# One batch's second query projection moved ahead of the other batch's norm, with new tables of where side work goes

### What does this kernel compute?

```python
x = x + L0_xattn(norm(x), ctx)      # q = norm(x) Wq + bq; softmax(q k^T / 32) ctx
x = x + L0_attn(norm(x))            # linear attention: 64 heads of 4, cumulative sums over the rows
x = x + L0_ffn(norm(x))             # 3 cycles of: 4-layer gate network, then x += gate * twist(x)
x = x + L1_xattn(norm(x), ctx)      # q = norm(x) Wq + bq; softmax(q k^T / 16) ctx, then Wv
x = x + L1_attn(norm(x))            # 16 heads of rank 64
x = x + L1_ffn(norm(x))             # attention over the 2 batches, then 8 experts with capacity
```

### Which lines change?

It does five things. (1) `("y", 0)` comes ahead of `("a", 1)` in `NORMS`, on POOL too. (2) New tables: batch 0's side work takes 38, 36 and 38 pieces (PE, ACT, DVE) of `attend(0)` where it took 30, 31 and 30, and `BETWEEN` has 9, 11 and 16 letters where it had 26, 23 and 25. (3) `between` drains batch 0's generator only; what is left of `linear_attention(1)` becomes the head of `attend(1)`'s side work. The filling matmuls fall from 101 to 7. (4) In `project`, the two halves of the query projection go to two PSUM banks and are released one by one, and the key bias product comes behind the projection by the key weight. (5) The first transposes of exponentials in `attend(1)` wait for the statistics of `("f", 1)`, the norm of `feed_forward(1)`, because `linear_attention(1)` still uses their PSUM banks.

```diff
-NORMS = [("x", 0), ("x", 1), ("a", 0), ("f", 0), ("a", 1), ("y", 0), ("f", 1), ("y", 1), ("l", 0), ("l", 1), ("m", 0),
+NORMS = [("x", 0), ("x", 1), ("a", 0), ("f", 0), ("y", 0), ("a", 1), ("f", 1), ("y", 1), ("l", 0), ("l", 1), ("m", 0),
...
-            (66, 67, 68, 69, 69, 72, 73, 76, 77, 81, 87, 89, 89, 92, 93, 95, 97, 100, 102, 103, 104, 105, 105, 110, 114,
-             120, 121, 122, 123, 127,),
...
+            (63, 63, 69, 71, 71, 73, 73, 75, 79, 79, 80, 81, 82, 82, 82, 86, 87, 89, 91, 92, 93, 96, 97, 99, 101,
+             102, 103, 103, 105, 106, 110, 111, 111, 113, 117, 120, 120, 120,),
...
 BETWEEN = (
-    "ayayayaaayyayaaayayayyayya",
...
+    "ayyaayaay",
...
-FILL_BETWEEN = {0: 8, 3: 6, 11: 52, 12: 6, 13: 16, 20: 13}
+FILL_BETWEEN = {2: 3, 4: 4}
...
         next(side0 if which == "y" else attention1, None)
-    for _ in chain(side0, attention1):
+    for _ in side0:
         pass
...
                 for e in range(DC):
                     for c in range(DC):
-                        mm = pe.matmul(ps[:, b1, e * SEQ:(e + 1) * SEQ], wx[:, 0, c, e * P:(e + 1) * P], xnT[:, c, :],
+                        mm = pe.matmul(ps[:, (b1, b0)[e], 0:SEQ], wx[:, 0, c, e * P:(e + 1) * P], xnT[:, c, :],
                                        start=(c == 0), stop=(c == DC - 1))
-                mm.then_inc(s("px_q"), 1)
-                yield
-                pe.wait_ge(s("qT"), k + 1)
+                    mm.then_inc(s("px_q"), 1)
+                yield
+                for e in range(DC):
+                    pe.wait_ge(s("qT"), DC * k + e + 1)
+                    for c in range(DC):
+                        mm = pe.matmul(ps[:, b2, c * SEQ:(c + 1) * SEQ], wx[:, 1, e, c * P:(c + 1) * P], qT[:, e, :],
+                                       start=(e == 0 and c == 0), stop=(e == DC - 1), skip_group_check=True)
+                mm.then_inc(s("px_qt"), 1)
...
                 j = L * NJ + u * NCH + c
                 pe.wait_ge(s("exp"), j + 1)
+                if (L, u, c) == (1, 0, 0):
+                    pe.wait_ge(s("var"), NORM["f", 1] + 1)
...
             between(PE, side0, attention1, lambda n: keep_busy(n, 0))
-            side1, entry = chain(feed_forward(1), project("y", 1)), enter_low_rank()
+            side1, entry = chain(attention1, feed_forward(1), project("y", 1)), enter_low_rank()
```

More of the change, by code:

```diff
@@ L75 @@
 )
-Y0_AT = 2
 SLOTS = 6
@@ L159 @@
 BETWEEN = (
-    "ayayayaaayyayaaayayayyayya",
-    "ayaaayaayyyyaaayyayyyaa",
-    "yaaaayaayyayayyayayaayaaa",
+    "ayyaayaay",
+    "yyyyaayayaa",
+    "yayaayyaaaaaaaaa",
 )
@@ L457, in _ @@
             sp.wait_ge(s("qt_lo"), 2 * B)
+            sp.wait_ge(s("px_q"), 2 * B * (DC + 1))
             load_vo(0)
@@ L539, in project @@
                     for e in range(DC):
-                        pe.matmul(ps[:, b0, t:t + 1], qT[:, e, t * P:(t + 1) * P], col[:, bk + e:bk + e + 1],
-                                  start=(e == 0), stop=(e == DC - 1))
-                for c in range(DC):
-                    for e in range(DC):
-                        mm = pe.matmul(ps[:, b2, c * SEQ:(c + 1) * SEQ], wx[:, 1, e, c * P:(c + 1) * P], qT[:, e, :],
+                        mm = pe.matmul(ps[:, b0, t:t + 1], qT[:, e, t * P:(t + 1) * P], col[:, bk + e:bk + e + 1],
                                        start=(e == 0), stop=(e == DC - 1))
-                mm.then_inc(s("px_qt"), 1)
+                mm.then_inc(s("px_q"), 1)
                 yield
@@ L1127, in project @@
                 if (what, b) == ("y", 0):
-                    act.wait_ge(s("px_q"), k + 1)
                     act.wait_ge(s("px_qt"), k)
                     for e in range(DC):
-                        q = act.activation(qT_of(what, b)[:, e, :], ps[:, side_banks(what, b)[1], e * SEQ:(e + 1) * SEQ], ACT.Identity,
-                                           bias=C("%s_bq%d" % (what, e)))
-                    q.then_inc(s("qT"), 1)
+                        act.wait_ge(s("px_q"), (DC + 1) * k + e + 1)
+                        act.activation(qT_of(what, b)[:, e, :], ps[:, side_banks(what, b)[1 - e], 0:SEQ], ACT.Identity,
+                                       bias=C("%s_bq%d" % (what, e))).then_inc(s("qT"), 1)
                 yield
@@ L1476, in linear_attention @@
                     n = 2 * b + t
-                    if b and t == Y0_AT:
-                        layernorm("y", 0)
                     if b:
@@ L1501, in _ @@
             layernorm("f", 0)
+            layernorm("y", 0)
             linear_attention(1)
-            if Y0_AT > 1:
-                layernorm("y", 0)
             layernorm("f", 1)
@@ L1616, in project @@
                     for e in range(DC):
-                        last = dve.tensor_scalar(qT[:, e, :], ps[:, b1, e * SEQ:(e + 1) * SEQ], C("%s_bq%d" % (what, e)), None, ALU.add)
-                    last.then_inc(s("qT"), 1)
+                        dve.wait_ge(s("px_q"), (DC + 1) * k + e + 1)
+                        dve.tensor_scalar(qT[:, e, :], ps[:, (b1, b0)[e], 0:SEQ], C("%s_bq%d" % (what, e)), None, ALU.add)\
+                            .then_inc(s("qT"), 1)
                 yield
                 dve.wait_ge(s("px_qt"), k + 1)
+                dve.wait_ge(s("qt_hi"), k + 1)
+                dve.tensor_tensor(qtl[:, 1, :, b * SEQ:(b + 1) * SEQ], bank(b2, a=DC), qtl[:, 0, :, b * SEQ:(b + 1) * SEQ],
+                                  ALU.subtract).then_inc(s("qt_lo"), 1)
                 r = slice(2 * b, 2 * b + 2)
+                dve.wait_ge(s("px_q"), (DC + 1) * (k + 1))
                 if k >= 2:
```

22 lines of the change are left out of this document (4 added, 18 removed), and 16 rows, old and new, of the table SIDE_AT.

### What does the profiler show before the change?

One profiled execution on the slowest core, in us unless ns is written; L12 is line 12 of the kernel. 1 busy time (PEld: TensorE's weight loads), 2 busy tenths in 40 slices (PEclk: granted clock), 3 DMA queues, 4 the chain that ended last, 5 costly groups with the idle time before them and its releaser, 6 DMA issues.

```text
span 542.0 us, 9438 instructions
## 1 busy us (share of the span) xinstructions
PE 511.1 (94%) x3562; PEld 354.4 (65%) x3562; DVE 347.6 (64%) x846; ACT 286.7 (53%) x631; POOL 89.6 (17%) x75
## 2 busy tenths in 40 slices
PE   8999999898999999999989999899999999999993
PEld 6665655465666655547645678688888878775552
DVE  4663646964547863447364647888888888766335
ACT  3785943537732137585346944788876545322111
POOL 2873121200010000000000230133320212110002
PEclk9999999999999999999999999999999999989998
DMA  9996450000000010000150013022218401694001
GB/s 289 307 279 135 100 117 1 0 1 1 1 1 1 1 29 1 2 0 1 28 205 2 1 33 125 0 79 80 79 64 305 162 1 46 220 350 162 1 0 40
DMA packets 45213, 44.06 MB, mean 81 GB/s; under 512 B 18672, under 2 KB 41200, under 8 KB 45040
## 3 DMA queue, kind: packets, MB, share of 16 engines
q1 hardware_dynamic: 44736, 42.72, 25.9%
q10 hardware_dynamic: 432, 0.73, 0.5%
HBM read 38.73 MB, written 0.52 MB: 72 GB/s over the span
## 4 chain that ended last, share of the span: by engine, by line
PE 63%; DVE 18%; issue 11%; ACT 6%; POOL 1%; DMA 1%; DVEq 0%; ACTq 0%; POOLq 0%
PE ps L685 10%; PE ps L712 7%; PE ps L822 6%; PE ps L838 6%; PE ps L697 4%; PE ps L714 4%; PE ps L1037 3%; PE ps L1065 3%; PE ps L744 2%; PE ps L807 2%; PE ps L795 2%; DVE mx L1734 1%; ACT arena L1221 1%; PE ps L532 1%; ACT arena L1236 1%
## 5 line engine op out<-in xcount | busy, mean ns | idle before, releaser
L685 PE MATMUL ps<-ctx_tr,qtl 128*128 128x512 f16 x384 | 90.5, 379 | 0.4 <-ACT ctx_tr L1213 0.4
L1734 DVE TENSOR_REDUCE mx<-arena 128x1 f32<-128x512 f32 x64 | 43.3, 683 | 36.3 <-ACT arena L1236 35.7
L1236 ACT ACTIVATE arena<-ps 128x512 f32<-128x512 f32 x64 | 38.0, 596 | 51.9 <-PE ps L685 51.6
L685 PEld LDWEIGHTS ps<-ctx_tr,qtl 128*128 128x128 f16 x384 | 36.9, 98 | 38.4 <-issue 1.4
L712 PE MATMUL ps<-ctx_nat,pth 128*128 128x512 f16 x172 | 58.2, 379 | 0.0
L1221 ACT ACTIVATE arena<-arena,small 128x512 f32<-128x512 f32 x64 | 45.7, 714 | 8.2 <-DVE small L1743 8.1
L838 PE MATMUL ps<-arena,ctx_tr 128*128 128x256 f16 x384 | 47.2, 273 | 0.1
L714 PE MATMUL ps<-ctx_nat,ptl 128*128 128x256 f16 x172 | 46.9, 273 | 0.0
L1466 POOL TENSOR_TENSOR rstd<-mv,small 128x2 f32<-128x2 f32 x13 | 9.1, 703 | 227.5 <-DVE mv L1588 223.9
L697 PE MATMUL ps<-const,arena 128*128 128x128 f32 x256 | 39.2, 276 | 6.8 <-ACT arena L1221 6.0
L1748 DVE TENSOR_TENSOR ptl<-ps,pth 128x512 f16<-128x512 f32 x43 | 29.5, 688 | 21.6 <-ACT pth L1229 21.5
(11 more groups left out here) (353 smaller groups left out, 1058.5 us busy)
## 6 DMA issues: line engine op xcount, KB each, us to landing
ctx_nat<-in_w_e SPq DMA_DIRECT2D x8, 1024.0 KB, 10.8
ctx_tr<-in_w_e SPq DMA_DIRECT2D x6, 1024.0 KB, 12.3
work<-in_ctx SPq DMA_DIRECT2D x8, 512.0 KB, 6.4
ctx_tr<-in_ctx SPq DMA_DIRECT2D x8, 512.0 KB, 8.3
work<-in_w_vo SPq DMA_DIRECT2D x8, 512.0 KB, 3.9
ctx_nat<-in_w_l SPq DMA_DIRECT2D x4, 512.0 KB, 5.3
arena<-in_w_e SPq DMA_DIRECT2D x2, 1024.0 KB, 7.3
wts<-in_rows SPq DMA_DIRECT2D x1, 1024.0 KB, 5.5
```

The costliest lines, as they stand in the source:

```text
L685: mm = pe.matmul(ps[:, n % 2, :], qtl[:, qh, d, u * P:(u + 1) * P], CT[:, t0:t0 + KT, kh, d, :], start=(i == 0 and d == 0), stop=(i == 2 a ...
L1236: act.activation(S[:, n % SRING, :], ps[:, n % 2, :], ACT.Copy).then_inc(s("score_copied"), 1)
L1734: dve.tensor_reduce(mx[:, u, c:c + 1], S[:, n % SRING, :], AX.X, ALU.max).then_inc(s("score_max"), 1)
```

### How long did it take before?

| what | value |
|---|---|
| median of three runs | 544.14 us |
| the profiled execution's own time | 543.79 us |
| its span | 542.0 us |
| PE busy | 511.1 us (94%) |
| DVE, ACT, POOL busy | 347.6, 286.7, 89.6 us |
| `attend(0)`, tiles 2 and 3 | 77.19 to 156.27 us |
| between the stages | 156.27 to 195.03 us |
| `attend(1)`, tiles 0 and 1 | 195.03 to 268.27 us |

### What happened to the run time?

The edit saved 1.6% of the run time.

The first comparison gave a median of 535.02 us for the changed kernel (four runs, 533.62 to 536.24) against 544.55 us beside it: ratio 0.984, 95% interval 0.9812 to 0.9869. The same kernel was run twice more beside the experiments: 538.42 against 543.40 us (0.9918, 0.9899 to 0.9938) and 536.91 against 542.03 us (0.9885, 0.9859 to 0.9910). Over its 16 runs the median is 537.4 us. So the change is a gain every time, of 0.8 to 1.6%, and why it is not the same each time is the best part of this case.

A forecast was written before the change was run, and what follows sets the result against it. PE was taken as the bound, the stretch between the stages as bound by `linear_attention(1)`'s DVE chain. -12.8 + 4.1 + 2.0 = -6.7 us from 543.79 gave 537.1, stated as 537.3; forecast case 534 to 540, range 532.5 to 543.5.

The forecast's parts named there:

- The clock: Rival: PE's clock falls behind gaps up to some 4 us at `attend(1)`'s head, adding 5 to 10 us; about 545; chance 0.05.
- The signs: Profile marks expected: stage gap, last value step, first transposes, tile 2 at 260 to 263; wrong if clock left 1.00 before 460.
- The stretch between the stages: From `attend(0)`'s last value step to `attend(1)`'s first score: 13.2 us instead of 38.76, so 25.6 us less.
- The moved work: PE work costed in full: 4.0 us of feed forward and transposes into `attend(0)`, 8.8 us of sums and output into `attend(1)`.
- The waits of the closer cycles: Feed forward cycles closer together: PE short by 1.2 us in `attend(0)` and 0.8 in `attend(1)`, together +2.0 us.
- The head of `attend(1)`: First score to first transposes of exponentials: 26.1 us, with PE waiting 5.7 us instead of about 1.6, +4.1 us.
- the last small operations: At `attend(1)`'s head on DVE: bias operations, addition to X and norm statistics, together estimated at 2.3 us.
- What I costed at nothing: Effects given no time, such as two-bank projection halves for batch 1 and in the first stage, covered by value steps.
- The two more loads of ACT's table: Extra function table loads from the order of exp and gelu: 2.6 us on ACT, PE cost taken as 0.
- Only moves: Rival: moved work waits for its predecessors in its new places, new gaps eat the gain; 543.6 us; chance 0.31.
- DVE holds PE: Rival: DVE takes three pieces before PE issues their inputs, delaying PE 3 x 3.5 us; 550.2 us; chance 0.09.

The follow-up runs named there:

- tight wait: Changed kernel, PE's wait ahead of `attend(1)`'s first transposes asking for the addition to X, not the statistics behind it; 534.24 us.
- all four edits: Changed kernel with wait on the addition to X, later cumulative sums, fillers at `attend(1)`'s head, two feed forward layers half a step later; 534.02 us, 0.9838 to before.
- old projection: Changed kernel with the earlier projection (one bank, one release, bias product ahead of the key weight), new tables kept; 537.64 us, 0.9899 to before.
- head filled: Changed kernel with 12, 5 and 18 filling matmuls in PE's three waits at the head of `attend(1)`; 535.19 us, 0.9853 to before.
- changed, third: The changed kernel run a third time, nothing altered; median 536.91 us, profiled span 535.8 us.
- changed, second: The changed kernel run a second time, nothing altered; median 538.42 us, profiled span 537.5 us.

### Why was the prediction right, and where it was not?

**The time.** 537.3 us was forecast; the medians are 535.02, 538.42 and 536.91, all inside 534 to 540. It is right in part by luck. The first profile is 10.2 us shorter than the one of before (542.0 to 531.8). Of these, 0.63 us in the opening and some 0.5 behind tile 2 are not shown to be the change's; the stages give 9.1 us, 2.4 more than the sum of 6.7, and 2.1 of those 2.4 come from places that I costed at nothing. The clock, to which I gave 0.05, then takes up to 4.8 us of it back. Two errors stand against each other, and the range held both.

| step | forecast | measured, first profile |
|---|---|---|
| between the stages | 13.2 us, -25.6 | 12.42, -26.3 |
| tiles 2, 3 of `attend(0)` | +4.0 work, +1.2 waits | +5.4 work, +1.7 waits |
| head of `attend(1)` | 26.1 us | 25.91 |
| from there to tile 2 | +5.3 (out of 8.8) and +0.8 | +4.85 |
| tiles 0, 1 of `attend(0)`, the opening | 0 | -1.37, -0.63 |
| behind tile 2 | 0 | -1.23 |

**The signs.** The first profile shows those that the forecast named, but for one: the first score 12.42 us behind the last value step (12 to 15), this one 5.1 us later than before (4 to 6), the first transposes 25.91 us behind the first score (25 to 27); but tile 2 starts at 259.30, ahead of the 260 to 263. In the second and third profile, with the low clock, the value step comes 6.7 to 6.8 us later and tile 2 at 264.6 to 264.7. That the granted clock leaves 1.00 before 460 us was named as a sign of being wrong, and in these two profiles it does: the part of the forecast that the clock stays up is refuted, though the time is not.

**The stretch between the stages** came out row by row: transposes of batch 1's norm 4.14 us behind T (161.39 to 165.53), for 4.6; the rest 8.3 for 8.6. That the norm of batch 0 would be ready at T was the step on which it hung, and PE goes on without a gap.

**The moved work was mis-sized.** PE's busy time in tiles 2 and 3 of `attend(0)` went from 74.14 to 79.51 us, and its idle time from 4.94 to 6.69. I had priced the three later layers of a cycle as a half and two quarters of the first. The groups of the kernel before, for its two cycles in that stretch (line, operation, count, busy us), say otherwise:

```profile
L609 PE MATMUL ps<-arena,wts 128*128 128x256 f32 x16 | 3.8, 379 | 0.0
...
L620 PE MATMUL ps<-wts 128*128 128x256 f32 x8 | 2.3, 405 | 1.3 <-ACT wts L1174 1.3
...
L636 PE MATMUL ps<-wts 64*128 64x256 f32 x4 | 1.4, 428 | 0.0
L627 PE MATMUL ps<-wts 128*64 128x256 f32 x4 | 1.3, 404 | 0.4 <-ACT wts L1181 0.4
```

A cycle keeps PE busy for 1.9, 1.15, 0.65 and 0.7 us: the later layers are three fifths and over a third of the first, together 2.5 us where I had 1.7, which is 0.8 of the 1.4 us. These rows were there to be read, where I had scaled one. (The terms as I had them add up to 3.9 us, not 4.0.) The waits are not where I put them either: the largest is 2.35 us for POOL's product, because the tables also moved the first cumulative sum of batch 0, a part of the change that I did not cost at all.

**The waits of the closer cycles** did not come. I had added 1.2 us in `attend(0)` and 0.8 in `attend(1)` for an update of x that PE would wait for. No wait of PE ahead of a first layer is in either stage, and all of PE's idle time there but POOL's wait and the head's went down a little: by 0.25 us in `attend(0)`, and in `attend(1)` behind the first transposes from 2.49 to 2.16 us. The 2.0 us of this term were replaced by the 2.0 that POOL's wait grew, at another place: that the sum of the waits in `attend(0)` comes near is chance.

**The head of `attend(1)`** was the risky term, with a wait that the trace of before did not show, and it held to 0.2 us. PE's idle time in it is 4.7 us with the wait that ends it, for 5.7 forecast; before it was 1.1 us (0.97 and 0.14 more), for which I had put about 1.6 without a row. What carried it was to follow DVE's queue, not PE's, from the point where both are known. The estimate of 2.3 us for the last small operations took in the new wait on the statistics; tight wait and all four edits put that wait's share at 1.06 us.

**What I costed at nothing.** In the first half of `attend(0)` the new projection alone gives 0.79 us (59.31 for 60.10), the new places alone 1.32 (58.78, old projection), both 1.37 (58.73): the two don't add up. PE's idle time that the profile shows falls from 0.87 to 0.16 us there, half of the gain; the other half is open. Of the 1.23 us behind tile 2 the table of the last entry gives 0.7. The remaining 0.5 are not shown to be the change's: the end of the kernel has its own stretches of low clock, which come and go (one at 471 to 475 us here, none there in head filled and in "changed, third", whose rests are 1.3 us shorter). The 0.63 us of the opening appear in no second profile of the changed kernel (17.09, 16.97): they were the execution's, not the change's. The two more loads of ACT's table (11 for 9) took ACT 1.28 us each. PE's waits for ACT in tiles 2 and 3 of `attend(0)`, where these two are, come to 3.4 us in all, for 3.8 before, so no cost shows; one of 0.92 us stands behind a load, as one of 1.06 us did before, and no run parts the load from it:

```profile
L1176 ACT ACT_TABLE_LOAD x5 | 6.4, 1283 | 8.8 <-PE ps L610 8.5
L1223 ACT ACT_TABLE_LOAD x5 | 6.4, 1283 | 0.1
```

**The rivals.** *Only moves* fell: the new gaps came to 1.7 and 3.3 us. *DVE holds PE* fell: at the three places named, PE waits for DVE nowhere. DVE itself waits for 3.51 us ahead of the update of the first cycle in `attend(0)` and for 0.54 ahead of the last addition, and PE's waits behind the first of these are for ACT; at the head DVE takes the addition to X at 197.66 us, without a wait. (The 0.60 us that PE waits for DVE in `attend(0)` are at another place, ahead of L585.) *The clock* was right in kind and wrong in place, price and chance. It stands behind shorter gaps than the 4 us I had named: in `attend(0)` behind one of 2.35 us, at the head behind 1.45 and 0.69 us in a row, with the fall coming while PE was back at work. At the head it stays low for some 10 us and costs 3.7, below the 5 to 10 that I gave for 10 us of PE work: some 2 of these 10 us are PE's wait of 2.10 us, which is there at either level. I had taken its absence behind gaps of 0.97 us, in one profile, as evidence against; one execution without a fall does not show that a kernel has none. The Trainium skill (TensorE: Matmul & The Clock Gate, What's actually happening) states that an idle engine is set back to 1.2 GHz and needs activity to leave it; the rows of "changed, second" at 94 to 98 and 197 to 209 us agree in direction, and in the first profile the same waits stood ahead of no fall.

### What carries over to other kernels?

Fillers are read by what they replace: 101 of them cost nothing, and the gain came from real work in the same waits. Ahead of moving work, follow the queue of the engine that will be late, down to the instruction that is waited for, and price every place that a table moves, not only those the change is about. Look at the granted clock in several executions of both kernels before a difference under 1% is put down to the code.

### What did the runs show of the hardware that I had not expected?

- The same program, with waits equal to 0.01 us, ran at 1.00 throughout 90 to 210 us in one execution and at 1.2 GHz for some 3 and 10 us in another. Most of the run-to-run spread goes with it: beside the experiments the kernel before took 541.7 to 542.6 us where its mean clock was 0.995 or more, 543.1 to 544.1 at 0.989 to 0.993, and 545.0 to 545.3 at 0.986. Not all does: the changed kernel took 534.11 us at 0.991 and 536.49 at 0.990.
- Waits of 2.35 us had a fall behind them in six of nine profiles; where that wait was 1.05 us, in neither of two.
- In this kernel moving PE's end of a chain over DVE and POOL did not hide it: 1.30 us taken from the wait for POOL came back as 0.82 us for ACT and 0.26 us for DVE.
